# TensorE signals once for several blocks instead of once for each

**Trace summary.** How to read it: one execution, slowest core, us unless ns; L and a number is a source line. 1 busy time by engine, 2 the same in 40 slices (tenths; PEclk the granted TensorE clock), 3 DMA queues, 4 the chain that set the end, 5 groups by cost and what they waited for, 6 DMA issues and landing times. The chain is left out here.

```text
span 703.6 us, 13635 instructions
## 1 busy us (share of the span) xinstructions
PE 594.2 (84%) x4143; PEld 545.4 (78%) x4143; DVE 453.5 (64%) x1389; ACT 360.8 (51%) x852; POOL 384.6 (55%) x473
## 2 busy tenths in 40 slices
PE   1779898989989898999855499999999999999400
PEld 1558787878878787888744399999999999999400
DVE  2537988888898988888654354555445554555273
ACT  3357585866758585675542245444544545444200
POOL 4323267667676776767565235556555555555500
PEclk9989999999999999999995599999999999999855
DMA  7990344332444433145411655655555556553099
GB/s 239 325 301 14 120 151 150 102 119 87 145 151 152 151 137 113 59 145 151 151 37 67 216 198 182 208 178 196 202 179 199 175 187 204 186 200 128 1 394 322
DMA packets 59761, 116.50 MB, mean 166 GB/s; under 512 B 8400, under 2 KB 35073, under 8 KB 59689
## 3 DMA queue, kind: packets, MB, share of 16 engines
q1 hardware_dynamic: 50792, 98.62, 41.7%
q0 software_dynamic: 8896, 17.00, 7.2%
HBM read 61.80 MB, written 25.63 MB: 124 GB/s over the span
## 5 line engine op out<-in xcount | busy, mean ns | idle before, releaser
L902 POOL DMA_INDIRECT parts<-adj_in,goes x150 | 145.7, 971 | 127.6 <-ACT adj_in L781 64.0
L852 POOL DMA_INDIRECT slots<-rows,dest x128 | 127.7, 997 | 43.4 <-issue 37.7
L781 ACT ACTIVATE adj_in<-adj_in,share 128x128 f32<-128x128 f32 x150 | 49.4, 392 | 136.4 <-issue 124.6
L943 DVE TENSOR_TENSOR adjT_lo<-ps_t,adjT_hi 128x512 fp32r<-128x512 f32 x128 | 88.2, 690 | 37.2 <-ACT adjT_hi L664 34.5
L664 ACT ACTIVATE adjT_hi<-ps_t 128x512 fp32r<-128x512 f32 x128 | 76.3, 597 | 58.8 <-PE ps_t L466 58.0
L466 PE MATMUL ps_t<-ident,adj_in 128*128 128x128 f32 x512 | 78.9, 278 | 17.3 <-POOL adj_in L838 17.3
L466 PEld LDWEIGHTS ps_t<-ident,adj_in 128*128 128x128 f32 x512 | 65.5, 144 | 35.3 <-issue 14.0
L1128 DVE CAST goes<-adj_in 128x3 int32<-128x3 f32 x50 | 10.2, 203 | 107.0 <-DMA parts<-adj_in,goes 97.9
L459 PE MATMUL ps_agg<-adjT_hi,xn_hi 128*128 128x512 f32 (+1 forms) x152 | 70.0, 460 | 8.0 <-DVE adjT_lo L943 7.9
L628 PE MATMUL ps_g<-W2e,hn 128*128 x600 | 71.0, 275 | 0.0
L628 PE MATMUL ps_y<-W2e,hb 128*128 x600 | 71.0, 275 | 0.0
(11 more groups left out here) (170 smaller groups left out, 1300.0 us busy)
## 6 DMA issues: line engine op xcount, KB each, us to landing
adj_in<-in_adj SPq DMA_DIRECT2D x16, 2048.0 KB, 10.2
W1cur<-W1e SPq DMA_DIRECT2D x26, 512.0 KB, 3.1
adj_in<-slots SPq DMA_DIRECT2D x50, 196.5 KB, 2.5
xn_hi<-W1e SPq DMA_DIRECT2D x12, 512.0 KB, 3.1
xn_lo<-W1e SPq DMA_DIRECT2D x12, 512.0 KB, 3.2
W1e<-parts SPq DMA_DIRECT2D x4, 1024.0 KB, 8.5
adj_in<-parts SPq DMA_DIRECT2D x4, 1024.0 KB, 16.3
out<-x_all SPq DMA_DIRECT2D x8, 512.0 KB, 6.1
```

What stands on the lines that cost most here:

```text
L781: ins = act.activation(ye[ku][:, j, :], yb[ku % 2][:, j, :], ACT.Copy, scale=share[ku][:, j:j + 1])
L852: pool.indirect_dma_start(out=slots, out_offset=bass.IndirectOffsetOnAxis(ap=dest[1 - par][:, c, j:j + 1], axis=0), in_=rows[1 - par][:, c ...
L902: pool.indirect_dma_start(out=parts, out_offset=bass.IndirectOffsetOnAxis(ap=goes[ku][:, j:j + 1], axis=0), in_=ye[ku][:, j, :], in_offset ...
L943: dve.tensor_tensor(adjT_lo[m % 2][:, :], ps_t[m % 2][:, :], adjT_hi[m % 2][:, :].bitcast(FP32), ALU.subtract).then_inc(s_lo, 1)
```

**Starting point.**

| | before |
|---|---|
| time, median of 3 runs | 698.41 us (698.39 to 702.24) |
| profiled execution, its own time | 705.33 us |
| span of that execution | 703.6 us |
| TensorE matmul busy (PE) | 594.2 us, 84% |
| TensorE weight load busy (PEld) | 545.4 us, 78% |
| VectorE busy (DVE) | 453.5 us, 64% |
| ScalarE busy (ACT) | 360.8 us, 51% |
| GpSimd busy (POOL) | 384.6 us, 55% |

**Task.**

```python
def gnn(x, adjacency, epsilon, W1, b1, rms_weight, W2, b2):      # D = 128, H = 512
    agg = epsilon * x + jnp.einsum('bnm,bmd->bnd', adjacency, x)
    h = jnp.einsum('bnd,dh->bnh', agg, W1) + b1
    h = jax.nn.silu(_rmsnorm(h, rms_weight))
    return jnp.einsum('bnh,hd->bnd', h, W2) + b2

def ffn(x, Wg, bg, W1, b1, W2, b2):                              # E = 8, K = 2, H = 512
    gate_scores = jnp.einsum('bsd,ed->bse', x, Wg) + bg
    topk_scores, topk_idx = jax.lax.top_k(gate_scores, K)
    topk_probs = jax.nn.softmax(topk_scores, axis=-1)
    combine = jnp.sum(topk_probs[..., None] * jax.nn.one_hot(topk_idx, E), axis=-2)
    out = jnp.zeros_like(x)
    for e in range(E):
        h = jax.nn.relu(jnp.einsum('bsd,hd->bsh', x, W1[e]) + b1[e])
        y = jnp.einsum('bsh,dh->bsd', h, W2[e]) + b2[e]
        out = out + combine[..., e:e + 1] * y
    return out

x = x + gnn(_layernorm(x), adj, ...)
x = x + ffn(_layernorm(x), ...)
```

**Change tried.** TensorE raises s_mm once a group, with the last adjacency product, instead of eight times. It raises s_h once for two blocks of the first layer, s_hT once for two chunks of hn transposes, and s_l1 once for two chunks of expert layer 1. The counts that the other engines wait for follow; where an engine waited for the first of two blocks, it now waits for both. No computation, buffer or order of instructions is changed.

```diff
--- before.py
+++ after.py
@@ -400,7 +400,7 @@
 
             def load_weights(t, k):
                 expert = sp.value_load(table[0:1, 0, bass.ds(t, 1)], min_val=0, max_val=E - 1)
-                wait(sp, s_l1, 4 * (t - 3))
+                wait(sp, s_l1, 2 * (t - 3))
                 sp.dma_start(W1cur[k][:, :, :].bitcast(FP32),
                              W1e[:, bass.ds(expert, 1), :, :].rearrange("p o s w -> p (o s) w").bitcast(FP32)
                              ).then_inc(s_W1cur[k], 16)
@@ -482,7 +482,8 @@
                         ins = three_passes(ps_agg[par][:, :], xn_hi[:, m, :], xn_lo[:, m, :],
                                            adjT_hi[m % 2][:, :], adjT_lo[m % 2][:, :],
                                            start=(m == 0), stop=(m == TPB - 1))
-                        ins.then_inc(s_mm, 1)
+                        if m == TPB - 1:
+                            ins.then_inc(s_mm, 1)
                         if m + 2 < TPB:
                             transpose_rows(par, m + 2)
                         elif has(g, -1):
@@ -500,8 +501,9 @@
                         else:
                             pe.wait_ge(s_hb, 4 * q + j - 1)
                         js = slice(j * P, (j + 1) * P)
-                        three_passes(ps_h[j % 2][:, :], aggT_hi[:, js], aggT_lo[:, js], W1_hi[:, :], W1_lo[:, :],
-                                     start=True, stop=True).then_inc(s_h, 1)
+                        ins = three_passes(ps_h[j % 2][:, :], aggT_hi[:, js], aggT_lo[:, js], W1_hi[:, :], W1_lo[:, :],
+                                           start=True, stop=True)
+                    ins.then_inc(s_h, 1)
 
                 def transpose_hidden(chunks):
                     q = g - 1
@@ -511,7 +513,7 @@
                         for j in range(GT):
                             ins = pe.transpose(ps_h[c % 2][:, j * P:(j + 1) * P],
                                                hn[:, j, c * P:(c + 1) * P], ident[:, :])
-                        ins.then_inc(s_hT, 1)
+                    ins.then_inc(s_hT, 1)
 
                 if has(g, 1):
                     pe.wait_ge(s_agg, g)
@@ -615,8 +617,10 @@
 
                         wait(pe, s_reluD if c % 2 else s_reluA, 2 * (u - 1) + c // 2 + 1)
                         cs = slice(c * P, (c + 1) * P)
-                        three_passes(ps_1[c][:, 0:TILE], W1cur[ku][:, 0, cs], W1cur[ku][:, 1, cs],
-                                     xeT_hi[ku % 2], xeT_lo[ku % 2], start=True, stop=True).then_inc(s_l1, 1)
+                        ins = three_passes(ps_1[c][:, 0:TILE], W1cur[ku][:, 0, cs], W1cur[ku][:, 1, cs],
+                                           xeT_hi[ku % 2], xeT_lo[ku % 2], start=True, stop=True)
+                        if c % 2:
+                            ins.then_inc(s_l1, 1)
                 if live(t, 2):
                     u, ku = t - 2, (k - 2) % 4
                     pe.wait_ge(s_reluA, 2 * u + 2)
@@ -680,7 +684,7 @@
                     if has(g, 1):
                         if j == 0:
                             wait(act, s_rms, g - 1)
-                            wait(act, s_hT, 4 * (g - 1))
+                            wait(act, s_hT, 2 * (g - 1))
                         act.wait_ge(s_hb, 4 * (g - 1) + j + 1)
 
                         act.activation(hn[:, j, :], hb[:, j, :], ACT.Square,
@@ -690,7 +694,7 @@
                     if has(g, 1):
                         if c == 0:
                             wait(act, s_y, g - 1)
-                        act.wait_ge(s_hT, 4 * (g - 1) + c + 1)
+                        act.wait_ge(s_hT, 2 * (g - 1) + c // 2 + 1)
                         act.activation(siluT[:, c, :], ps_h[c % 2][:, :], ACT.Silu,
                                        scale=rmsT[:, c:c + 1]).then_inc(s_silu, 1)
 
@@ -734,7 +738,7 @@
                     high_half(b + 1, 0)
                 evac(9)
                 if has(g, 0):
-                    act.wait_ge(s_mm, TPB * g + TPB)
+                    act.wait_ge(s_mm, g + 1)
                     act.activation(aggT_hi[:, :], ps_agg[par][:, :], ACT.Copy).then_inc(s_aggh, 1)
                 if par == 1 and has(g, -1):
                     normalise(b + 1, 1)
@@ -759,7 +763,7 @@
             def tile(t, k):
                 if live(t, 0):
                     act.wait_ge(s_eT, t + 1)
-                    wait(act, s_l1, 4 * (t - 1))
+                    wait(act, s_l1, 2 * (t - 1))
                     act.activation(xeT_hi[k % 2], ps_e[k % 2][:, 0:TILE], ACT.Copy).then_inc(s_eTh, 1)
                     act.wait_ge(s_slot[k], 16 * (t // 4 + 1) if isinstance(t, int) else t * 4 + (16 - 4 * k))
                     wait(act, s_share, t - 3)
@@ -767,7 +771,7 @@
                 if live(t, 1):
                     u, ku = t - 1, (k - 1) % 4
                     for c in (0, 2):
-                        act.wait_ge(s_l1, 4 * u + c + 1)
+                        act.wait_ge(s_l1, 2 * u + c // 2 + 1)
                         wait(act, s_l2, u - 1)
                         act.activation(hT[ku % 2][:, c, :], ps_1[c][:, 0:TILE], ACT.Relu,
                                        bias=bcur[ku][:, CB1 + c:CB1 + c + 1]).then_inc(s_reluA, 1)
@@ -966,7 +970,7 @@
                 def add_b1(tiles):
                     if has(g, 1):
                         for j in tiles:
-                            dve.wait_ge(s_h, 4 * (g - 1) + j + 1)
+                            dve.wait_ge(s_h, 2 * (g - 1) + j // 2 + 1)
                             dve.tensor_tensor(hb[:, j, :], ps_h[j % 2][:, :], b1s[:, :], ALU.add).then_inc(s_hb, 1)
 
                 def best(c, src):
@@ -1021,7 +1025,7 @@
                 if has(g, 1):
                     q = g - 1
                     dve.wait_ge(s_rms, q + 1)
-                    wait(dve, s_hT, 4 * q)
+                    wait(dve, s_hT, 2 * q)
                     for j in range(GT // 2):
                         ins = dve.tensor_scalar(hn[:, j, :], hb[:, j, :], rms_rstd[:, j:j + 1], None, ALU.mult)
                     ins.then_inc(s_hn, 1)
@@ -1143,7 +1147,7 @@
                 if live(t, 1):
                     u, ku = t - 1, (k - 1) % 4
                     for c in (1, 3):
-                        dve.wait_ge(s_l1, 4 * u + c + 1)
+                        dve.wait_ge(s_l1, 2 * u + c // 2 + 1)
                         wait(dve, s_l2, u - 1)
                         dve.tensor_scalar(hT[ku % 2][:, c, :], ps_1[c][:, 0:TILE],
                                           bcur[ku][:, CB1 + c:CB1 + c + 1], 0.0,
```

**Predicted.** TensorE was taken to bound the kernel where the change acts, busy for 594 of 703.6 us. The sum was 698.4 + 2 to 4 us, less what is absorbed: predicted 700.8 us, range 697.0 to 705.5.

**Outcome.** The edit cost 0.66% of the run time.

| | before | after |
|---|---|---|
| time, median | 700.44 us (30 runs) | 705.67 us (30 runs) |
| ratio, with its 95% interval | 1 | 1.0066 (1.0051 to 1.008) |
| span of the profiled execution | 703.6 us | 703.6 us |
| TensorE matmul busy | 594.2 us | 596.2 us |

A forecast was written before the change was run, and what follows sets the result against it.

The forecast's parts named there:

- Nothing is saved on TensorE's own stream: All 276 dropped increments on TensorE: no price found, matmuls behind a signalling one start 0.17 us after it, so no saving.
- the prediction's way to a faster kernel: TensorE: 276 increments at an estimated 25 ns give 6.9 us, kernel at 692; faster by over 1% had chance 0.04.
- The late ReLU: Expert loop: even ReLU waits about 0.5 us for one more triple, result wanted 2.7 us later; nothing lost.
- The late hb: Grouped part: hb of block 0 waits for the second triple, VectorE regains most in later gaps; 0 to 0.1 us a group.
- The Silu: Grouped part: third hn chunk's Silu starts late and the second layer waits; about 0.25 us a group, 4 us in 16.
- the absorption: Grouped part: some of the Silu's delay is absorbed where TensorE waited for VectorE anyway; no separate size given.

**Why the prediction was right, and where a size was off.**

**The main cause.** The loss is one late handover. TensorE transposes chunks 3 and 4 of the normalised hidden rows; with one signal for both, ScalarE starts the Silu of chunk 3 only after chunk 4. It then ends after TensorE has come to the second layer, which waits for it in every group. The second layer's weight loads wait 4.0 us for Silu in the profile after and 0.0 before, and the distance of the second layers of two groups grew from 40.61 to 41.25 us. With this one part of the change alone the kernel took 702.38 us against 697.23 us for the kernel before, run again alongside (ratio 1.0061, 1.0017 to 1.0105), about the ratio of the whole change, 1.0066 (1.0051 to 1.008). With all of the change but this part it took 697.92 us (ratio 1.0007, 0.9976 to 1.0037), and two groups took 40.61 us. From the first to the last second layer, with one stretch of lowered clock in either, one execution of that kernel took 302.75 us and one of the kernel after 307.44 us. With only chunks 3 and 4 signalled one by one, and everything else changed, the ratio was 1.0007 (0.9981 to 1.0032).

**Nothing is saved on TensorE's own stream: right.** The prediction read it from matmuls that start equally far apart behind a signalling and a silent one. The kernel with all changes but the hn transposes has 244 signals fewer and isn't faster (ratio 1.0007, 0.9976 to 1.0037). With 784 signals more the kernel took 1.8 us longer, with an interval from nothing to 3.6 us, at most 4.6 ns a signal; two groups and two expert tiles took as long as without them, 40.60 and 10.22 us. So the prediction's way to a faster kernel, an estimated 25 ns of TensorE's time for each signal, is ruled out. The Trainium skill, "TensorE: Matmul & The Clock Gate", section "The cost: per-tile semaphore tail", says that increments serialise and fits about 26 ns for each to the tail behind tiles packed side by side on TensorE. By that figure 784 signals would cost an estimated 20.6 us if each held the stream; they don't in this kernel, and no run here packs tiles.

**The late ReLU costs nothing, since its result is wanted only after a whole second layer: right.** This is the ReLU of the even chunks of expert layer 1, which now waits for one more chunk. The expert loop took 247.0 us from its first to its last layer-2 matmul in the kernel after, and 247.0 us in the one with the hn transposes alone merged, where these signals are as before.

**The late hb costs 0 to 0.1 us a group: right, at the lower end.** hb is the first layer's result with its bias, which VectorE now takes up only when two blocks are there. It waits 9.7 us in all for the first layer (1.8 us before), 0.70 us in one group, and TensorE doesn't feel it: its next wait for VectorE is 0.28 us before and after, and two groups take 40.61 us with this part in and the hn transposes as before.

**The Silu costs 0.25 us a group, 4 us in 16, less what is absorbed: the mechanism right, the size too small.** The term that was mis-sized is the absorption: the forecast took 2.4 us for a term of 4, without a row that shows what would absorb the rest. Nothing was absorbed. TensorE's other waits for VectorE, 0.28 us ahead of the fourth adjacency product of a group and 1.5 us ahead of the hn transposes of every second group, kept their length. That fits the order of the work, in which VectorE and ScalarE get their input for these from the delayed TensorE and move with it; no run tested it by itself. The stretch from the transposes of chunks 3 and 4 to the second layer grew by 0.25 us in one group of the two (2.23 to 2.48 us), as forecast, and by 0.33 us in the other (2.13 to 2.46 us); start to start, two groups lose 0.64 us, of which the second pair of chunks makes 0.55 us. The remaining 0.09 us, the first pair, was not in the sum.

**The number.** The forecast was 2.4 us over the kernel before, and the measured ratio makes 4.6 us, nearly twice that and within the forecast's range for the difference (1.4 us less to 7.1 us more). The kernel before itself took 700.44 us here against the 698.41 us that the forecast started from, so the 705.67 us after lie 4.9 us over the 700.8 us named, and 0.2 us over the top of the range as it was written, 705.5; with the ratio on 698.41 us they would be 703.0 us. The range was wide enough for the missing absorption, but the direction and the place of the loss were not luck: the second layer waits where the forecast said.

**What to carry to other kernels.**

In this kernel a signal on a matmul costs at most 4.6 ns and perhaps nothing, so merging signals saves nothing that shows and delays a consumer by the length of the work merged in. Ask of each merged signal where its consumer's result is next wanted: here three merges were free (no reader, or slack behind it), and the one that wasn't fed an engine just ahead of a hard wait. Don't count on the pacing engine's other waits to absorb a delay on it when the engines that it waits for are fed by itself: here those waits kept their length.

**What the runs showed of the hardware.**

Short stretches of lowered clock, which move the time of single executions. TensorE pauses for 1.5 us ahead of the hn transposes in every second group. Through most of these pauses and the work behind them the granted clock stays at 1.00; around the end of some it drops. The kernel before, windows of 2 us around two such pauses (columns: window; its length; busy us and instructions of PE, PEld, DVE, ACT, POOL; granted clock; DMA share; GB/s):

```profile
112.00:114.00 2.00, 1.28 (x6) 1.28 (x7) 1.90 (x7) 0.06 (x1) 1.54 (x2) 0.62 0.65 168
114.00:116.00 2.00, 2.00 (x9) 1.61 (x8) 1.78 (x8) 1.31 (x2) 1.46 (x2) 0.52 1.03 408
116.00:118.00 2.00, 2.00 (x17) 1.82 (x16) 1.34 (x5) 1.52 (x3) 1.63 (x2) 1.00 0.99 394
```

```profile
154.00:156.00 2.00, 1.17 (x10) 1.13 (x10) 1.90 (x7) 0.41 (x1) 1.53 (x3) 1.00 0.68 150
156.00:158.00 2.00, 2.00 (x16) 1.83 (x15) 1.79 (x8) 1.76 (x4) 1.55 (x2) 1.00 1.02 401
```

In the first one the clock lay near the lower of its two levels, 1.2 of 2.4 GHz, for about 3.4 us. That group took 22.63 us (second layers at 95.79 and 118.42) against 21.14 us for one without the drop (178.48 to 199.62), so a drop costs about 1.5 us. The profiled execution of the kernel before had two of them in the steady groups, that of the kernel after one, that of the kernel with only the second pair signalled one by one none. A third drop in the kernel before came near the end of the first part, just behind a pause of 1.9 us (345.5 to 347.4), and lies in this window:

```profile
346.00:352.00 6.00, 4.62 (x21) 3.96 (x22) 3.29 (x13) 2.85 (x8) 1.23 (x2) 0.72 0.02 6
```

This is why single profiled spans hide a difference of 4.6 us, and why the distance of groups without a drop was used here. What decides whether a pause brings a drop was not tested.
